# First layer of a recurrent stack: the scaling of the state's rounding goes to ScalarE, its second half later in VectorE's order

**Profile.** The page is one execution under the profiler, slowest core; times in us unless marked ns, Lnnn a source line. Parts: engine busy times, 40 slices in busy tenths (PEclk is TensorE's granted clock), DMA queues, the critical chain, the costliest instruction groups (busy, mean ns, idle before and its releaser), DMA issues. The chain is left out here.

```text
span 2285.2 us, 30596 instructions
## 1 busy us (share of the span) xinstructions
PE 1954.7 (86%) x10748; PEld 1523.7 (67%) x10764; DVE 1298.7 (57%) x2470; ACT 648.1 (28%) x1368; POOL 71.3 (3%) x92
## 2 busy tenths in 40 slices
PE   1999967999956999889599999999989962999992
PEld 1487735999925778778276766767643441999991
DVE  5678877333346667667777767777753330333332
ACT  1334432111111444444242322223213210322220
POOL 1000000000000000000000000000000004000005
PEclk6899977999976999999899999999999975999996
DMA  5000002300000512112400000000015004111103
GB/s 141 13 1 0 0 28 60 89 0 0 0 28 6 178 37 60 44 38 46 126 1 1 1 1 1 0 0 0 1 45 212 0 15 145 33 32 35 34 28 117
DMA packets 64628, 91.29 MB, mean 40 GB/s; under 512 B 4789, under 2 KB 43707, under 8 KB 64286
## 3 DMA queue, kind: packets, MB, share of 16 engines
q1 hardware_dynamic: 61138, 81.83, 12.0%
q0 software_dynamic: 3072, 8.39, 1.1%
q10 hardware_dynamic: 348, 0.15, 0.0%
HBM read 73.34 MB, written 17.02 MB: 40 GB/s over the span
## 5 line engine op out<-in xcount | busy, mean ns | idle before, releaser
L1058 PE MATMUL bank<-tail_parts 128*128 128x512 f32 x2592 | 618.8, 397 | 47.6 <-DVE tail_parts L1465 17.7
L1058 PEld LDWEIGHTS bank<-tail_parts 128*128 128x128 f32 x2592 | 485.2, 190 | 158.9 <-issue 45.1
L1049 ACT ACTIVATE tail_parts<-arena 128x512 fp32r<-128x512 f32 (+1 forms) x241 | 125.3, 554 | 177.8 <-DVE arena L1480 138.7
L2314 ACT ACTIVATE arena<-bank,arena 128x128 f32<-128x128 f32 x312 | 89.0, 368 | 208.1 <-PE bank L2288 107.1
L2288 PE MATMUL bank<-arena,tail_experts 128*128 128x128 f32 x1248 | 145.7, 276 | 0.0
L2288 PEld LDWEIGHTS bank<-arena,tail_experts 128*128 128x128 f32 x1248 | 142.5, 192 | 0.1
L1679 PE MATMUL bank<-arena 128*128 128x512 f32 x256 | 125.3, 616 | 8.6 <-DVE arena L1818 8.6
L1750 ACT ACTIVATE arena<-arena 128x512 f32<-128x512 f32 x64 | 40.5, 632 | 302.6 <-DVE arena L1828 302.6
L2338 DVE COPY tail_experts<-arena 128x2048 f32 x39 | 47.9, 1227 | 107.4 <-PE bank L2288 107.3
L403 PE MATMUL bank<-arena 128*128 128x64 f32 x792 | 96.4, 280 | 6.3 <-DVE arena L429 6.3
L1738 ACT ACTIVATE arena<-bank,arena 128x512 f32<-128x512 f32 x128 | 86.9, 682 | 49.1 <-PE bank L1058 44.5
(11 more groups left out here) (331 smaller groups left out, 2958.6 us busy)
## 6 DMA issues: line engine op xcount, KB each, us to landing
arena<-router_weights SPq DMA_DIRECT2D x32, 512.0 KB, 4.9
arena<-in_L_ffn_W_dram SPq DMA_DIRECT2D x16, 512.0 KB, 11.1
arena<-in_L_ffn_W_dram SPq DMA_DIRECT2D x8, 1024.0 KB, 13.0
arena<-in_L_cond_qkv_w_dram SPq DMA_DIRECT2D x1, 6144.0 KB, 23.1
slot_inputs<-arena SPq DMA_DIRECT2D x2, 2496.0 KB, 18.3
arena<-slot_inputs SPq DMA_DIRECT2D x39, 128.0 KB, 2.0
slot_outputs<-arena SPq DMA_DIRECT2D x39, 128.0 KB, 1.7
arena<-in_x_dram SPq DMA_DIRECT2D x2, 1024.0 KB, 10.4
```

What stands on the lines that cost most here:

```text
L1049: return nc.scalar.activation(high, x, ACT.Copy) if by_act else nc.vector.tensor_copy(high, x)
L1058: last = nc.tensor.matmul(to, w(a, k), x(b, k), start=start and k == 0 and i == 0, stop=stop and k == chunks - 1 and i == 2)
L2314: nc.scalar.activation(to[:, a, :], of[:, a * P:(a + 1) * P], ACT.Gelu, bias=m.biasB[:, bass.ds(e * HC + (at + a), 1)]).then_inc(out, 1)
```

**Timings so far.**

| | us |
|---|---|
| time, median of 3 runs | 2293.9 (2293.02 to 2294.58) |
| the profiled execution's own time | 2287.01 |
| its span in the profile | 2285.2 |
| PE busy | 1954.7 (86%) |
| DVE (VectorE) busy | 1298.7 (57%) |
| ACT (ScalarE) busy | 648.1 (28%) |

**Computes.**

```python
h = bitlinear(x, w_gate_up)          # x: the GRU's states
a, b = jnp.split(h, 2, axis=-1)
h = jax.nn.silu(a) * b
return bitlinear(h, w_down)

def _quant_act(x):
    scale = 127.0 / jnp.clip(jnp.max(jnp.abs(x), axis=-1, keepdims=True), EPS, None)
    xq = jnp.clip(jnp.round(x * scale), -128.0, 127.0) / scale
```

**Patch.** The first half of the rounding (multiply by the reciprocal, add ROUND) becomes a ScalarE activation, placed behind the first recurrent step's activations and ahead of the first gate sigmoid of the round. VectorE keeps the second half (subtract ROUND, clip at 127) and does it behind the first half of the gated product. `act_gate` holds L546, `dve_hidden` L582 and L587.

```diff
@@ act_round
         if works(g):
             gru.act(act, g * 2)
+        if works(g - 1):
+            act.wait_ge(s.h_recip, g)
+            wait(act, s.h_quant, g - 1)
+            nc.scalar.activation(hround, HS[:, 0:D], ACT.Identity, bias=m.round,
+                                 scale=amax[(p + 1) % 2][:, 2:3]).then_inc(s.h_rounded, 1)
         if works(g - 2):
             act_gate(g, p, 0)
@@ dve_round
             nc.vector.tensor_scalar(a[:, 4:5], a[:, 1:2], m.wscale[:, 0:1], None, ALU.mult).then_inc(s.h_deq, 1)
-            dve.wait_ge(s.h_recip, g)
-            nc.vector.tensor_scalar(hround, HS[:, 0:D], a[:, 2:3], ROUND, ALU.mult, ALU.add).then_inc(s.h_rounded, 1)
-            dve.wait_ge(s.h_rounded, g)
-            nc.vector.tensor_scalar(hq, hround, ROUND, 127.0, ALU.subtract, ALU.min).then_inc(s.h_quant, 1)
         if works(g - 2):
             dve_hidden(g, p, 0)
+        if works(g - 1):
+            dve.wait_ge(s.h_rounded, g)
+            wait(dve, s.hq_transposed, g - 1)
+            nc.vector.tensor_scalar(hq, hround, ROUND, 127.0, ALU.subtract, ALU.min).then_inc(s.h_quant, 1)
         if works(g):
             gru.dve(dve, g * 2 + 1, 2 * p + 1)
```

**Outcome.** Change in run time: +0.46%.

The kernel became slower: 2302.53 us (median of 14, 2295.71 to 2308.62) against 2292.51 us (median of 14, 2286.76 to 2294.94), a ratio of 1.0046 with a 95% interval of 1.0035 to 1.0058. The range 2297.5 to 2304.5 held it, and the direction was the one forecast; the step of one round that the forecast rests on was too small.

A forecast was written before the change was run, and what follows sets the result against it. VectorE was taken to set the pace in the first layer's rounds, with ScalarE's order deciding: 14 rounds losing 0.45 us give 6.3 us, plus about 0.7 us in the sixteenth, 7 us in all, so 2301 us, range 2297.5 to 2304.5.

The forecast's parts named there:

- the step of one round that the forecast rests on: First layer's rounds: one round, 12.05 us before the change, was to grow by 0.45 us.
- VectorE sets the pace in this part of the round: First layer, row maximum to second recurrent step: VectorE runs without idle time; nothing behind has slack to recover its delay.
- VectorE trades an instruction for a wait: First layer's rounds: VectorE loses the 0.52 us scaling but waits for the gate's sigmoid; L420 starts at 214.84, not 214.39.
- The size of a round's loss, 0.45 us: First layer: late sigmoid L546 delays the gated product, then L611 and L420, so each round grows by 0.45 us.
- the new activation: ScalarE, ahead of sigmoid L546: 128x256 out of PSUM, existing one 0.383 us, next instruction estimated to start 0.26 us later.
- The sum, 7 us: First layer: 6.3 us over 14 rounds with recurrent step and gate, plus about 0.7 us in the sixteenth.
- the 0.7 us forecast: First layer's sixteenth round: gate and up products wait for the later L611, costing about 0.7 us.
- The way to the other side: Gate's sigmoid in time: VectorE keeps 0.52 us in 15 rounds, about 2286 us; faster by over 0.2% given 0.04.

**Why the prediction was right, and where it fell short.**

**The main cause of the slowdown is the order of ScalarE's instructions.** The new scaling was put ahead of the round's first gate sigmoid and waits for the reciprocal that VectorE has yet to compute. ScalarE, which would have had the sigmoid ready before VectorE asked for it, stands still for 1.6 to 1.7 us, and VectorE then stands still for 1.1 to 1.2 us in each round until the sigmoid is done. With the same scaling moved behind the sigmoid, and nothing else altered, the kernel took 2284.67 us instead of 2302.53 us, and went from 1.0046 to 0.9977 of the time before. That ScalarE takes nothing out of order is also what the Trainium skill states ("PSUM — Partial Sum Buffer", section "Engine vs sequencer instructions": the queues of ScalarE and VectorE are strictly first in, first out), and the traces agree: after the wait of 1.63 us the sigmoid comes behind the scaling, at 220.99 us, though TensorE's product for it (L497) had ended at 217.69 us.

**That VectorE sets the pace in this part of the round, so that its delay is the round's:** right. From the row maximum to the second recurrent product the stretch went from 3.02 to 3.66 us (3.74 in every second round), and two rounds from 23.61 to 24.99 us, 0.69 us a round. The rest of the round took none of it back.

**That VectorE trades an instruction for a wait:** right, and the parts show it. With the second half's move alone two rounds took 23.37 us instead of 23.61 us and the kernel 2287.46 us against 2291.14 us, so by itself that part costs nothing. With the scaling's move alone two rounds took 24.61 us and the kernel 2294.71 us. Both together took 24.99 us, more than the parts add up to: done at once, the second half falls into the wait for the sigmoid, and done behind the gated product it adds 0.19 us to each round. The forecast counted this with 0.21 us.

**The size of a round's loss, 0.45 us:** too small; it measured 0.69 us. The term that was mis-sized is the new activation. The forecast took it for a copy of 0.383 us behind which the next starts 0.26 us later. It measured 0.56 us, and the sigmoid starts 0.46 us after it (220.53 to 220.99). That is 0.20 of the missing 0.24 us; most of the rest comes from every second round, in which the scaling starts 0.28 us after the reciprocal's start instead of 0.20 us. The length went with the operands that are read per row, scale and bias: with neither (the copy) 384 ns, with a scale and the same function 474 ns, with scale and bias 564 ns. With the scale alone the sigmoid started 0.37 us after the scaling. The last step also changed the function from Copy to Identity, so it is not shown that the bias alone makes it. Rows of the trace before could have warned of it: the hidden values' rounding, 128x1024 with scale and bias (L573), took 1.25 us, and the copy of 128x1024 (L561) took 1.03 us, though from other types and another memory.

```profile
204.78 1.25 ACT L573 ACTIVATE tail_recurrent<-tail_recurrent,arena 128x1024 f32<-128x1024 f32 x1
...
211.30 1.03 ACT L561 ACTIVATE tail_recurrent<-bank 128x1024 bf16<-128x1024 bf16 x1
```

The Trainium skill has the same price ("ScalarE: Activation LUTs", section "What ACT_TABLE_LOAD costs": each operand of one value per partition adds about 93 ns); the 90 ns measured for the scale agree.

**The sum, 7 us:** 14 rounds at 0.69 us are 9.7 us, and the medians differ by 10.0 us. The last part of the layer, from the last row maximum on, was 0.9 us longer (29.5 to 30.4 us) against the 0.7 us forecast. The forecast 2301 us stands near the measured 2302.5 us partly by luck: the kernel before itself measured 1.4 us less than its first runs had given.

A kernel's times also go with TensorE's mean granted clock, which differs between its executions: the kernel before took 2287.0 us at 0.918 and above (11 of 26 executions) and 2293.1 us below (15). At 0.918 and above the change took 2297.2 us (4 of 14), the scaling's move alone 2294.6 us (10 of 12), the second half's alone 2284.8 us (4 of 12), and the scaling behind the sigmoid 2284.2 us (7 of 9). These differences to the kernel before, 10.2, 7.6, -2.2 and -2.8 us, fit seven times the differences of two rounds: 9.7, 7.0, -1.7 and -2.9 us.

**The way to the other side, a sigmoid that is out in time,** was priced at 0.52 us saved in each round. It is what the other order on ScalarE brings, but it saved 0.2 us a round (23.61 to 23.20 us for two), since the second step's sigmoid, behind ScalarE's copies, then holds the second recurrent product back by some 0.3 us. That its 2284.67 us lie near the 2286 us given for this way is therefore no sign that the price was right.

**What to carry to other kernels.**

An engine's program order is part of the price of an instruction that is moved to it: look at what stands behind the new instruction, and whether the new one's wait ends later than the one that others need. Here the wait for the reciprocal belonged behind the sigmoid that was already free to run, and the same instructions in that order were faster than the original. Cost a moved instruction by a row with the same operands (scale and bias per row), not only the same shape.

**What the runs showed of the hardware that was not expected.**

In this kernel an instruction of VectorE that waits for the one just before it started later than one that doesn't. Behind the same 0.48 us scaling (128x256 out of PSUM) the dependent second half started 0.52 us after it, and the independent gated product 0.40 us after it. These two are different operations, but in the trace before another instruction that waits for one of 0.48 us, a small multiplication behind the addition of the residual, also started 0.52 us after it:

```profile
208.08 0.48 DVE L626 SCALAR_TENSOR_TENSOR arena<-bank,arena 128x256 f32<-128x256 f32 x1
...
208.60 0.21 DVE L632 TENSOR_SCALAR arena<-arena,tail_recurrent 128x1 f32<-128x1 f32 x1
```

Over two rounds the move alone saved 0.24 us (23.61 to 23.37), 0.12 us a round. The Trainium skill reports a measurement of eight copies in which a semaphore after each cost nothing extra ("VectorE: DVE Perf Modes", section "The DRAIN you can't avoid"). No run here repeats that case: here two orders of the same instructions are compared, and the one with the wait right behind its producer was the longer.

TensorE's granted clock fell in the changed kernel in the middle of the layer, where before it didn't. The views by stretch, with TensorE's busy time and count first and the granted clock behind POOL's, before the change and after it:

```profile
110.00:140.00 30.00, 27.18 (x224) 25.28 (x225) 15.46 (x47) 8.57 (x25) 0.00 (x0) 1.00 0.01 1
140.00:155.00 15.00, 13.88 (x108) 11.63 (x109) 12.90 (x41) 6.30 (x15) 0.00 (x0) 1.00 0.01 2
155.00:170.00 15.00, 14.53 (x121) 12.38 (x121) 13.00 (x34) 7.01 (x17) 0.00 (x0) 1.00 0.00 1
```

```profile
110.00:140.00 30.00, 26.70 (x219) 24.72 (x219) 14.03 (x45) 9.37 (x27) 0.00 (x0) 1.00 0.01 1
140.00:155.00 15.00, 14.00 (x79) 12.28 (x78) 10.83 (x30) 4.80 (x12) 0.00 (x0) 0.69 0.01 2
155.00:170.00 15.00, 14.73 (x112) 12.77 (x113) 10.23 (x28) 6.16 (x14) 0.00 (x0) 0.85 0.01 1
```

From 110 to 140 us, ahead of the fall, TensorE was busy for 26.70 us, against 27.18 us before the change. A clock of 0.69 is a stretch spent partly at 2.4 and partly at 1.2 GHz: in slices of 6 us from 144 to 162 us it reads 0.65, 0.50 and 0.71. The two rounds in it took 13.09 and 13.45 us; with the constant added by VectorE, at a clock of 1.00, the same two took 11.30 and 11.82 us. Less the 0.16 us by which that kernel is shorter in two rounds, the lower clock cost this execution about 3.3 us. In one profile each, the three kernels in which VectorE waits for the sigmoid had such a dip somewhere between 140 and 280 us (0.89 in one stretch of 15 us in the other two, and in one of them once more, 0.83 from 270 to 280 us), and the three without that wait had none. Of the 14 timed executions of the changed kernel the fastest, 2295.71 us, had a mean granted clock of 0.920 over the whole span, and the slowest, 2308.62 us, 0.913. What makes the clock fall wasn't tested.
